# Causal attention in steps of four key blocks of one head, with three score buffers and one PSUM bank for all other products

## The chip, the cores and the metric

One Trainium2 chip, all 8 cores, one program on each. Core c works on batch c // 2 and on one half (512 of 1024 columns, that is 8 of 16 heads) of the output; no core talks to another. The metric is device time in microseconds (us) of the slowest core; lower is better.

## The reference

For each of 4 batches x is 4096 x 1024 in float32. The weights are seeded random, and so is x.

```
xn = (x - mean(x)) / sqrt(var(x) + 1e-5)              # per row
qkv = xn @ qkv_weights                                # 1024 -> 3072
q = heads of qkv[:, 0:1024], 16 heads of 64           # row s, head h
v = heads of qkv[:, 2048:3072]
k = transpose(heads of qkv[:, 1024:2048], (0, 2, 3, 1)).reshape(-1, S, 64)
a = softmax(causal_mask(q @ k.T / 8))                 # per head, 4096 x 4096
s = a @ v
x_scale = max(abs(xn), 1e-6) / 127 ; x_q = round(xn / x_scale)
g = silu((x_q @ weight_q.T) * x_scale * weight_scale + bias)
out = x + s * g
```

The key matrix is a 64 x 4096 array read again as 4096 x 64: key j is made of 64 values of channel j // 64, taken from 64 rows of x in a row. So every key needs rows from a stripe of the whole sequence, and no score can start before the K product has gone over all 4096 rows. V and Q keep their rows.

## The kernel before

x is worked on in 32 blocks of 128 rows, and in 8 chunks of 512 query rows. An order for all engines is written once by the class `Plan` as a list of events, and each engine's program walks that list and takes the events that concern it; so each engine runs its instructions in list order, and semaphores join them.

**First part** (`first_part`). For each block i: `load` (SP, 512 KB, four buffers `xst`), `stats` (VectorE bn_stats and bn_aggr, then three small GpSimd operations for `rstd` and `nmr`), `norm` (ScalarE writes the normalised block `xnb`), `tr` (TensorE transposes it into a `pm` bank, VectorE copies it to `xnT`), `kk` (the K product, 32 matmuls of 256 columns into `sT`, two at a time on the two column halves of the array), `scat` (VectorE casts the K product into `kT`, at the stride that the reference's reshape asks for) and `vv` (the V product, 8 matmuls of 512 columns into one bank of `O`, evacuated by ScalarE into `v_aug`, which has a 65th column of ones per head for the row sums). On VectorE the copy of block i+1 stands ahead of the statistics of block i+3. The load of `Wv` is started by GpSimd at the start, V is four blocks behind K.

**Second part** (`second_part`). The unit of attention is one key block for a pair of heads: `sc` (TensorE, two matmuls of 64 x 512, head 0 of the pair on the lower 64 partitions and head 1 on the upper 64, into one of two `sT` buffers of two banks), one exponential of 1024 columns on ScalarE into one of seven `eT`, and `av` (TensorE, eight matmuls of 65 columns whose weights are 128 x 128 pieces of `eT`, into `O`, two banks, one per head). There are 576 units, chunks from 7 down to 0, four pairs per chunk. A unit on the diagonal is narrower (1024, 768, 512, 256 columns) and is masked by VectorE (`mk`). `av` is three to five units behind `sc`. At the end of a pair `norm_o` (reciprocal and multiply, VectorE) empties `O`, `out` multiplies by the gate (VectorE), GpSimd adds the residual, and SP stores. The score of unit u waits for the exponential of unit u-2.

Between units the planner lays the other products into the TensorE queue, one matmul at a time, at a pace (`pace`) set by due times: `q` (Q of a chunk and pair, 8 matmuls of 512), `xt` (8 transposes of the quantised block) and `f` (the int8 product, 8 matmuls of 512). Their results use the two `pm` banks in turn and are evacuated by VectorE; behind `f` come a GpSimd addition, a tanh on ScalarE (`th`) and a VectorE product (`gm`). `xt` is fed by `pl` (SP), `pn` (GpSimd), `pm` and `pq` (VectorE).

PSUM has 8 banks: `sT` 2 x 2, `O` 2, `pm` 2.

Of the kernel before, what the change touches and what calls it, by code (L numbers as in the profile page):

```python
# [14 lines left out]
D = 1024  # L15
DL = 512
NPAIR = 4
# [6 lines left out]
NE = 7  # L24
VLAG = 4
LAG, HOLD = 3, 2


class Plan:
# [3 lines left out]

    def __init__(self, NT, NC):
        self.NT, self.NC = NT, NC  # L40
        self.seq = []
        CH = list(range(NC - 1, -1, -1))
        self.units = [(c, P, jb) for c in CH for P in range(NPAIR) for jb in range(4 * c + 4)]
        self.group = {(c, P): n for n, (c, P) in enumerate((c, P) for c in CH for P in range(NPAIR))}
# [4 lines left out]
        for e in self.seq:  # L49
            kind = e[0]  # L50
            if kind in ("q", "f") and e[-1] < 7:
                continue
            key = e[:-1] if kind in ("q", "f") else e
            for name in (kind,) + (("bank",) if kind in ("q", "f", "xt") else ()):
                self.place[name, key] = count.get(name, 0)
                count[name] = count.get(name, 0) + 1
        self.ngroup = len(self.group)
# [702 lines left out]
```

## Time and profile before

| | |
|---|---|
| median of 2 runs | 709.46 us (708.05 to 710.88) |
| the profiled execution, its own time | 709.56 us |
| its span, slowest core | 708.0 us (cores 703.9 to 708.0) |
| granted TensorE clock, mean | 0.984 to 0.987 of 2.4 GHz on all cores |
| PE busy | 646.6 us, 91% |
| ScalarE (ACT) busy | 578.4 us, 82% |
| VectorE (DVE) busy | 370.1 us, 52% |
| GpSimd (POOL) busy | 162.3 us, 23% |
| exponentials | 576, 503.3 us |
| HBM read and written | 49.32 MB and 8.39 MB |

The page is one execution on the slowest core. PE is the matmul side of TensorE and PEld its weight loads; matmuls are pipelined, so that a stretch that shows PE busy throughout need not be full. The span is 1.56 us shorter than the time of the same execution. Where start times of neighbouring rows are compared, it is the distance from start to start (the pitch) that counts, as durations overlap.

### The profile page before, as it was taken

Reading aid. Unit: us, or ns where it says so; the run is one execution under the profiler, and the core shown is the slowest. Engines: PE = TensorE matmul, PEld = TensorE weight load, DVE = VectorE, ACT = ScalarE, POOL = GpSimd, SP = SyncE. Lnnn points to the kernel's source line nnn. Section 1 sums busy time; section 2 is a strip of 40 time slices with the busy share of each in tenths; the row PEclk is TensorE's granted clock in tenths of the full one; section 3 lists DMA queues with packets and bytes.
Section 4 is the critical chain, followed back from the end, with each engine's and each line's share of the span. In section 5 each row is a group of like instructions: output and inputs, shape, how many; then the busy total and the mean of one; then the engine's idle time right before and its main releaser. Section 6 shows DMA issues by size and latency. Waiting matters only on the chain.

```text
span 708.0 us, 20162 instructions; the slowest of 8 cores (703.9 to 708.0 us)
## 1 busy us (share of the span) xinstructions
PE 646.6 (91%) x7680; PEld 349.6 (49%) x7680; DVE 370.1 (52%) x737; ACT 578.4 (82%) x675; POOL 162.3 (23%) x204
## 2 busy tenths in 40 slices
PE   1799999999999999999999999999999999999984
PEld 0657667754444444444444444444444444444442
DVE  2756666734744543443444454445455455555666
ACT  3334444428899999999999999999999999999993
POOL 3332222311311221211211212132221112222223
PEclk9999999999999999999999999999999999999995
DMA  8949335111120211203203220222222222142224
GB/s 256 219 93 292 128 130 199 33 47 55 51 91 3 90 28 65 62 1 91 62 1 91 62 60 3 91 62 61 61 62 62 60 62 62 31 121 60 51 73 119
DMA packets 47741, 57.43 MB, mean 81 GB/s; under 512 B 2336, under 2 KB 38176, under 8 KB 47648
## 3 DMA queue, kind: packets, MB, share of 16 engines
q1 hardware_dynamic: 44096, 52.44, 24.0%
q0 software_dynamic: 3120, 3.15, 3.0%
q8 instruction: 64, 1.05, 0.6%
q10 hardware_dynamic: 432, 0.56, 0.2%
q14 instruction: 29, 0.24, 0.1%
HBM read 49.32 MB, written 8.39 MB: 82 GB/s over the span
## 4 chain that ended last, share of the span: by engine, by line
PE 44%; ACT 39%; issue 9%; DMA 4%; DVE 2%; POOL 0%; SPq 0%; POOLq 0%; ACTq 0%; DVEq 0%
ACT eT L562 37%; PE sT L662 10%; PE O L681 10%; PE O L614 8%; PE sT L600 7%; DMA Wv<-wv 3%; PE pm L634 3%; PE pm L646 3%; ACT th L556 2%; PE pm L585 2%; DMA w8s<-wk 2%; PE pm L623 1%; DVE eT L510 1%; DVE on L520 0%; DVE on L528 0%
## 5 line engine op out<-in xcount | busy, mean ns | idle before, releaser
L562 ACT ACTIVATE eT<-sT 128x1024 bf16<-128x1024 f32 (+1 forms) x576 | 503.3, 973 | 21.9 <-PE sT L662 18.0
L681 PE MATMUL O<-v_aug,eT 128*128 128x65 bf16 x4224 | 220.2, 196 | 6.2 <-DVE eT L510 3.4
L681 PEld LDWEIGHTS O<-v_aug,eT 128*128 128x128 bf16 x4224 | 158.3, 98 | 113.8 <-issue 108.5
L662 PE MATMUL sT<-xnT,kT 64*128 64x512 bf16 (+3 forms) x896 | 167.0, 366 | 22.1 <-ACT eT L562 17.2
L662 PEld LDWEIGHTS sT<-xnT,kT 64*128 64x128 bf16 x896 | 49.1, 93 | 120.9 <-issue 114.3
L646 PE MATMUL pm<-w8s,xqT 128*128 128x512 bf16 x256 | 92.4, 381 | 0.9 <-DVE xqT L481 0.9
L634 PE MATMUL pm<-xnT,Wq 128*128 128x512 bf16 x256 | 90.7, 381 | 0.0
L430 POOL TENSOR_TENSOR outs<-on,xres 128x512 f32<-128x512 f32 x32 | 41.3, 1289 | 213.3 <-DVE on L528 213.3
L551 ACT ACTIVATE v_aug<-O 128x512 bf16<-128x512 f32 x32 | 19.2, 600 | 69.3 <-PE O L614 69.3
L422 POOL TENSOR_TENSOR z<-z,biaB 128x512 f32<-128x512 f32 x32 | 40.8, 1275 | 151.7 <-DVE z L495 151.6
L510 DVE TENSOR_TENSOR eT<-eT,keep 128x256 bf16<-128x256 bf16 x128 | 46.3, 379 | 46.3 <-ACT eT L562 44.6
L495 DVE SCALAR_TENSOR_TENSOR z<-pm,xsc,wscB 128x512 f32<-128x512 f32 x32 | 24.0, 749 | 79.1 <-PE pm L646 78.6
L600 PE MATMUL sT<-Wk,xnT 128*64 128x256 bf16 x1024 | 63.7, 279 | 1.3 <-DVE xnT L448 1.3
L614 PE MATMUL O<-Wv,xnT 128*128 128x512 bf16 x256 | 62.1, 388 | 2.2 <-DMA Wv<-wv 2.2
L417 POOL TENSOR_SCALAR x<-x,rstd,nmr 128x1024 f32<-128x1024 f32 x32 | 40.2, 1255 | 78.0 <-DMA x<-x 78.0
L600 PEld LDWEIGHTS sT<-Wk,xnT 128*64 128x64 bf16 x1024 | 54.8, 112 | 5.2 <-issue 2.0
L546 ACT ACTIVATE xnb<-xst,nmr,rstd 128x1024 bf16<-128x1024 f32 x32 | 39.6, 1239 | 18.2 <-POOL nmr L411 15.2
L662 PE MATMUL sT<-qlast,kT 64*128 64x512 bf16 (+3 forms) x256 | 48.7, 374 | 4.7 <-ACT eT L562 4.0
L486 DVE TENSOR_SCALAR xnT<-pm 128x512 bf16<-128x512 f32 x28 | 19.3, 690 | 59.8 <-PE pm L634 59.8
L440 DVE BATCH_NORM_STATS2 bnst<-xst 128x6 f32<-128x512 f32 x64 | 40.9, 680 | 11.6 <-DMA xst<-x 11.6
L448 DVE COPY xnT<-pm 128x1024 bf16<-128x1024 bf16 x32 | 22.0, 689 | 40.1 <-PE pm L585 39.8
L461 DVE TENSOR_REDUCE amx<-x 128x1 f32<-128x1024 f32 x32 | 38.7, 1209 | 0.9 <-POOL x L417 0.9
(44 smaller groups left out, 416.5 us busy)
## 6 DMA issues: line engine op xcount, KB each, us to landing
xst<-x SPq DMA_DIRECT2D x32, 512.0 KB, 4.7
x<-x SPq DMA_DIRECT2D x32, 512.0 KB, 4.3
xres<-xr SPq DMA_DIRECT2D x32, 256.0 KB, 4.3
out<-outs SPq DMA_DIRECT2D x32, 256.0 KB, 2.6
Wq<-wk SPq DMA_DIRECT2D x2, 512.0 KB, 7.7
w8s<-wk SPq DMA_DIRECT2D x2, 512.0 KB, 10.4
Wv<-wv POOLq DMA_DIRECT2D x1, 1024.0 KB, 21.1
Wq<-wq POOLq DMA_DIRECT2D x1, 1024.0 KB, 16.9
```

The costliest lines, as they stand in the source:

```text
L417: g.tensor_scalar(x2[n % 2][:], x2[n % 2][:], rstd[:, i:i + 1], nmr[:, i:i + 1], ALU.mult, ALU.add).then_inc(s_pn, 1)
L422: g.tensor_tensor(z1[:], z1[:], biaB[:], ALU.add).then_inc(s_z, 1)
L430: g.tensor_tensor(outs[b][:], on[:], xres[b][:], ALU.add).then_inc(s_res, 1)
L440: v.bn_stats(bnst[:, b, 6 * h:6 * h + 6], xst[i % 4][:, 512 * h:512 * h + 512]).then_inc(s_bn, 1)
L510: v.tensor_tensor(dg, dg, keep[:].unsqueeze(1).to_broadcast([128, 2, 128]), ALU.min).then_inc(s_msk, 1)
L562: a.activation(eT[u % NE][:].rearrange("p (b n) -> p b n", b=2)[:, :, o:512], sT[u % 2][:].rearrange("p (b n) -> p b n", b=2)[:, :, o:512] ...
L600: ins = t.matmul(sT[i % 2][64 * h:64 * h + 64, 256 * m:256 * m + 256], xnT[:, c, k, 128 * j + 64 * m:128 * j + 64 * m + 64], Wkv[:, k, :, ...
L614: ins = t.matmul(vp, xnT[:, c, k, 128 * j:128 * j + 128], Wv[:, k, :], start=(k == 0), stop=(k == 7))
L634: ins = t.matmul(pm[b % 2][:], Wq[:, k, 128 * f:128 * f + 128], xnT[:, c, k, :], start=(k == 0), stop=(k == 7))
L646: ins = t.matmul(pm[b % 2][:], xqT[plan.at("xt", i) % 2][:, k, :], w8s[:, k, :], start=(k == 0), stop=(k == 7))
L662: ins = t.matmul(sT[u % 2][:, 512 * h + o:512 * h + 512], kT[64 * h:64 * h + 64, P, 128 * jb:128 * jb + 128], qT[c][64 * h:64 * h + 64, P, ...
L681: ins = t.matmul(O[:, 512 * h + 65 * it:512 * h + 65 * it + 65], eT[u % NE][:, 512 * h + 128 * it:512 * h + 128 * it + 128], v_aug[:, jb, ...
```

## The change

- The unit of order in the second part is a step: four key blocks (512 keys) of one head, as two units of two key blocks. Even key blocks of a head lie on the lower 64 partitions of `kT`, odd ones on the upper 64. So a unit is again two matmuls of 64 x 512 and one exponential of 1024 columns, and there are again 576 (288 steps). On the diagonal a head has exponentials of 896 and 384 columns in place of a pair's 1024, 768, 512 and 256. The columns of the K weights are reordered on the host for it.
- Both halves now need the same head's queries. `qT` holds the two heads of a pair on the two halves as before, and a copy `qS` with the halves exchanged is made by two DMAs from SP (`swap`, ring of three).
- `O` is one bank (four query blocks of one head), and there are 64 head ends with a `norm_o` each in place of 32 pair ends.
- `sT` has three buffers (6 banks): a score waits for the exponential of unit u-3. `pm` is one bank: `q`, `xt`, `f` and late `V` products wait for the evacuation of the one before. In the first part the transposes use the banks `O` and `pm`.
- In the TensorE queue both units of a step stand together (4 matmuls), then the 16 matmuls of `av` of two steps before, then other products.
- Only 8 of 32 V products (`va`, `vae`) are left in the first part, after every second block from 17 on, into the third `sT` buffer. 24 (`vv`) are laid between steps and evacuated by VectorE.
- `scat` goes from VectorE to ScalarE. The load of `Wv` is started at block 5 and that of `Wq` at block 12 (before: at the start, and at block 6).
- Chunks go 2, 3, 4, 5, 6, 7, 1, 0; the `f` work of chunks 1 and 0 is laid beside chunk 7.
- `on` has three buffers; the residual is added in place and stored from there. `eT` has six buffers.

Cut to its core:

```
-NE = 7
-VLAG = 4
-LAG, HOLD = 3, 2
+NE = 6
+NON = 3
+NQS = 3
+LAG = 2
+QAHEAD = 4
+NV1 = 8
+ORDER = (2, 3, 4, 5, 6, 7, 1, 0)
+GATE_AT = {1: 2, 0: 3}
...
-    sT = [ps(f"sT{i}", [128, 1024], F32) for i in range(2)]
-    O = ps("O", [128, 1024], F32)
-    pm = [ps(f"pm{i}", [128, 512], F32) for i in range(2)]
+    sT = [ps(f"sT{i}", [128, 1024], F32) for i in range(3)]
+    O = ps("O", [128, 512], F32)
+    pm = ps("pm", [128, 512], F32)
+    trb = [O, pm]
...
+            elif e[0] == "swap":
+                c, P = e[1:]
+                m = plan.pair[c, P]
+                s.wait_ge(s_free, plan.bank("q", c, P) + 1)
+                if m >= NQS:
+                    s.wait_ge(s_sc, 2 * final[m - NQS] + 2)
+                for o in (0, 64):
+                    s.dma_start(out=qS[m % NQS][o:o + 64, :],
+                                in_=qT[c][64 - o:128 - o, P, :]).then_inc(s_swap[m % NQS], 16)
...
+            elif e[0] == "scat":
+                i = e[1]
+                kd = kT[:].rearrange("p h t (e m) -> p (h t e) m", m=G)
+                a.wait_ge(s_k, i + 1)
+                a.activation(kd[:, :, 2 * i:2 * i + 2], sT[i % 2][:, 0:512].rearrange(
+                    "p (m n) -> p n m", m=2), AF.Copy).then_inc(s_sca, 1)
...
         def bank_free(b):
-            if b >= 2:
-                t.wait_ge(s_free, b - 1)
+            if b:
+                t.wait_ge(s_free, b)
             else:
-                t.wait_ge(s_xT, NT - 1 + b)
+                t.wait_ge(s_xT, NT)
...
+                for unit in (0, 1):
+                    u = 2 * n + unit
+                    if u >= 3 and u - 2 > exps:
+                        t.wait_ge(s_exp, u - 2)
+                        exps = u - 2
+                    for up in (1, 0):
+                        at, q0 = half(s == c, 2 * unit + up)
+                        rhs = own if up == h % 2 else other
+                        ins = t.matmul(sT[u % 3][:, at:at + 512 - q0],
+                                       kT[64 * up:64 * up + 64, h, 2 * s + unit, :],
+                                       rhs[64 * up:64 * up + 64, q0:512], start=True, stop=True)
+                    ins.then_inc(s_sc, 1)
```

TensorE's queue in the first part, between blocks 16 and 19 (L585 and L623 are the transposes, L600 and L638 the K product, L614 and L651 the V product; the line numbers are those of each kernel). Before:

```order
L585 MATMUL pm1<-idb_s,xnb1 128x128 x8
L600 MATMUL sT0<-Wk,xnT 64x256 x32
L614 MATMUL O<-Wv,xnT 128x512 x8
L585 MATMUL pm0<-idb_s,xnb0 128x128 x8
L600 MATMUL sT1<-Wk,xnT 64x256 x32
L614 MATMUL O<-Wv,xnT 128x512 x8
```

And changed:

```order
L623 MATMUL O<-idb_s,xnb0 128x128 x8
L638 MATMUL sT1<-Wk,xnT 64x256 x32
L651 MATMUL sT2<-Wv,xnT 128x512 x8
L623 MATMUL pm<-idb_s,xnb1 128x128 x8
L638 MATMUL sT0<-Wk,xnT 64x256 x32
L623 MATMUL O<-idb_s,xnb0 128x128 x8
```

A V product stands behind every second block, and behind none of the first 17, in place of every one. On VectorE in the first part, one block of each kernel. Before:

```order
L448 COPY xnT<-pm 128x8x128
L455 CAST kT<-sT 128x256x2
L440 BN_STATS bnst<-xst 128x6 x2
L443 BN_AGGR mv<-bnst 128x2
L448 COPY xnT<-pm 128x8x128
```

And changed:

```order
L481 COPY xnT<-O 128x8x128
L473 BN_STATS bnst<-xst 128x6 x2
L476 BN_AGGR mv<-bnst 128x2
L481 COPY xnT<-pm 128x8x128
L473 BN_STATS bnst<-xst 128x6 x2
```

The cast of the K product, which stood between the copy and the statistics, is gone from this queue. TensorE's queue at the start of the second part of the changed kernel (L720 scores, L682 Q, L662 late V, L745 `av`):

```order
L720 MATMUL sT0<-qS0,kT 128x512
L720 MATMUL sT0<-qfirst,kT 128x512
L720 MATMUL sT1<-qS0,kT 128x512
L720 MATMUL sT1<-qfirst,kT 128x512
L682 MATMUL pm<-xnT,Wq 128x512 x8
L662 MATMUL pm<-Wv,xnT 128x512 x7
L720 MATMUL sT2<-qS0,kT 128x512
L720 MATMUL sT2<-qfirst,kT 128x512
L720 MATMUL sT0<-qS0,kT 128x512
L720 MATMUL sT0<-qfirst,kT 128x512
L662 MATMUL pm<-Wv,xnT 128x512 x15
```

Here 30 matmuls of other products follow the first two steps; a group of eight ends with an evacuation of `pm` on which the next group waits. Later, in the middle of the program, the same queue (L694 is the int8 product) reads:

```order
L720 MATMUL sT2<-xnT,kT 128x512
L720 MATMUL sT2<-qS1,kT 128x512
L720 MATMUL sT0<-xnT,kT 128x512
L720 MATMUL sT0<-qS1,kT 128x512
L745 MATMUL O<-v_aug,eT4 128x65 x8
L745 MATMUL O<-v_aug,eT5 128x65 x8
L694 MATMUL pm<-w8s,xqT1 128x512 x2
```

where before a unit's two scores, the eight `av` matmuls and one or two others took turns: the changes between 64-row and 128-row matmuls are halved.

## Rows read from the trace of the kernel before

**Rows 1.** Windows: stretch, its length, busy us (x) PE PEld DVE ACT POOL, PE clock, DMA share, GB/s

```profile
27.00:29.00 2.00, 0.56 (x12) 0.28 (x6) 1.75 (x4) 1.19 (x1) 0.54 (x2) 1.00 1.11 263
...
37.00:39.00 2.00, 2.00 (x6) 0.72 (x5) 0.00 (x0) 0.00 (x0) 0.78 (x2) 0.50 0.64 248
...
75.00:100.00 25.00, 25.00 (x296) 17.52 (x292) 16.26 (x32) 11.17 (x13) 6.39 (x18) 1.00 0.38 128
...
200.00:250.00 50.00, 48.04 (x593) 23.89 (x592) 22.74 (x46) 49.51 (x57) 10.04 (x8) 1.00 0.21 65
```

**Rows 2.** Timeline, TensorE in the first part: start, length, engine, line, operation, count

```profile
79.66 1.90 PE L614 MATMUL O<-Wv,xnT 128*128 128x512 bf16 x8
...
81.94 1.94 PE L600 MATMUL sT<-Wk,xnT 128*64 128x256 bf16 x32
...
83.81 1.90 PE L614 MATMUL O<-Wv,xnT 128*128 128x512 bf16 x8
```

**Rows 3.** Timeline of the first blocks

```profile
18.94 3.62 PE L600 MATMUL sT<-Wk,xnT 128*64 128x256 bf16 x32 [1.29 <-DVE xnT L448]
...
27.26 1.28 DVE L440 BATCH_NORM_STATS2 bnst<-xst 128x6 f32<-128x512 f32 x2
...
31.87 0.61 PE L585 MATMUL pm<-idb_s,xnb 128*128 128x128 bf16 x8 [0.21 <-ACT xnb L546]
32.41 1.94 PE L600 MATMUL sT<-Wk,xnT 128*64 128x256 bf16 x32
```

**Rows 4.** The page, GB/s that the DMA engines moved, in 40 slices of 17.7 us

```profile
GB/s 256 219 93 292 128 130 199 33 47 55 51 91 3 90 28 65 62 1 91 62 1 91 62 60 3 91 62 61 61 62 62 60 62 62 31 121 60 51 73 119
```

**Rows 5.** Groups by line and form: count, busy, mean ns, idle before

```profile
L562 ACT ACTIVATE eT<-sT 128x1024 bf16<-128x1024 f32 x480 | 452.7, 1043 | 19.7 <-PE sT L662 16.4
...
L562 ACT ACTIVATE eT<-sT 128x256 bf16<-128x256 f32 x32 | 12.3, 385 | 1.5 <-PE sT L662 1.1
```

**Rows 6.** Groups by line, evacuations of 512 columns

```profile
L455 DVE CAST kT<-sT 128x512 bf16<-128x512 f32 x32 | 21.8, 682 | 0.2 <-PE sT L600 0.2
...
L486 DVE TENSOR_SCALAR xnT<-pm 128x512 bf16<-128x512 f32 x28 | 19.3, 690 | 59.8 <-PE pm L634 59.8
...
L551 ACT ACTIVATE v_aug<-O 128x512 bf16<-128x512 f32 x32 | 19.2, 600 | 69.3 <-PE O L614 69.3
```

**Rows 7.** Timeline, ScalarE in the steady second part

```profile
299.15 0.62 ACT L556 ACTIVATE th<-z 128x512 f32<-128x512 f32 x1
299.67 12.72 ACT L562 ACTIVATE eT<-sT 128x1024 bf16<-128x1024 f32 x14
```

**Rows 8.** Timeline, TensorE in the steady second part

```profile
301.75 0.39 PE L662 MATMUL sT<-xnT,kT 64*128 64x512 bf16 x2
...
302.07 0.42 PE L681 MATMUL O<-v_aug,eT 128*128 128x65 bf16 x8
...
302.32 0.38 PE L634 MATMUL pm<-xnT,Wq 128*128 128x512 bf16 x1
...
302.66 0.39 PE L662 MATMUL sT<-xnT,kT 64*128 64x512 bf16 x2
```

**Rows 9.** Timeline, longer runs of one kind of matmul on TensorE

```profile
166.99 0.66 PE L681 MATMUL O<-v_aug,eT 128*128 128x65 bf16 x16
...
167.48 0.60 PE L634 MATMUL pm<-xnT,Wq 128*128 128x512 bf16 x2
...
168.01 0.39 PE L662 MATMUL sT<-qlast,kT 64*128 64x512 bf16 x2
```

**Rows 10.** Timeline near the end, two units' scores together

```profile
687.75 0.56 PE L662 MATMUL sT<-xnT,kT 64*128 64x512 bf16 x4 [0.97 <-ACT eT L562]
...
688.24 0.81 PE L681 MATMUL O<-v_aug,eT 128*128 128x65 bf16 x14
```

**Rows 11.** First scores and last exponentials

```profile
158.90 0.39 PE L662 MATMUL sT<-qlast,kT 64*128 64x512 bf16 x2
...
697.54 1.05 ACT L562 ACTIVATE eT<-sT 128x512 bf16<-128x512 f32 x2 [0.45 <-PE sT L662]
```

More of the change, by code:

```diff
@@ L115, in steps @@
[L115 to L128 removed]
+        index = self.index
@@ L164, in step, with blocked @@
             if e[0] == "q" and e[-1] == 7:
-                have.add(e[:-1])
+                have.add(e[1:3])
+                seq.append(("swap",) + e[1:3])
+            if e[0] == "vv" and e[-1] == 7:
+                stored.add(e[1])
             if e[0] == "f" and e[-1] == 7:
-                later.append((now["u"] + 4, ("th", e[1])))
+                later.append((now["u"] + 2, ("th", e[1])))
+        def blocked():
+            e = steps[now["n"]]["e"]
+            if e[0] != "q":
+                return False
+            m = self.pair[e[1:3]]
+            return m >= NQS and final[m - NQS] > now["u"]
         def pace(u):
@@ L171, in pace @@
             for s in steps[now["n"]:]:
[L172 removed]
+                while v < s["by"] and v < N:
                     r += room[v]
@@ L177, in pace @@
             return most
-        def av(u):
-            c, P, jb = units[u]
-            if u == NU - 1 and jb >= 4 * c:
-                seq.append(("mk", u))
-            seq.append(("av", u))
-            if jb == 4 * c + 3:
-                n = self.group[c, P]
-                seq.append(("norm_o", n))
-                while any(4 * c + j not in gated for j in range(4)):
-                    if later:
-                        due(later[0][0])
-                    else:
-                        step()
-                seq.append(("out", n))
@@ L194, in second_part, with ready, leave, av @@
-        pend = []
-        for _ in range(9):
-            step()
+        def ready(m):
+            c = order[m][0]
+            return all(4 * c + j in gated for j in range(4))
+        def leave(m):
+            while not ready(m):
+                if later:
+                    due(later[0][0])
+                else:
+                    step()
+            waiting.remove(m)
+            seq.append(("out", m))
+        def av(n):
+            c, h, s = its[n]
+            m = self.pair[c, h // 2]
+            while any(i not in stored for i in range(4 * s, 4 * s + 4)):
+                step()
+            seq.append(("av", n))
+            if s == c:
+                if h % 2 == 0:
+                    while waiting and waiting[0] <= m - NON:
+                        leave(waiting[0])
+                seq.append(("norm_o", self.group[c, h]))
+                if h % 2 == 1:
+                    waiting.append(m)
@@ L227, in build_program @@
     plan = Plan(NT, NC)
-    units = plan.units
-    NG = plan.ngroup
-    chunk_pair = {n: cp for cp, n in plan.group.items()}
+    its = plan.its
+    NI = len(its)
+    NP = len(plan.pair)
+    order = {m: cp for cp, m in plan.pair.items()}
+    heads = {g: ch for ch, g in plan.group.items()}
     nc = bass.Bass("TRN2", target_bir_lowering=False)
@@ L689, in build_program @@
     prepared = [e[1] for e in plan.seq if e[0] == "pq"]
-    ends = [max(u for u, (c, P, jb) in enumerate(units) if (c, P) == chunk_pair[n]) for n in range(NG)]
     with nc.Block() as block:
```

416 lines of the change are left out of this document (217 added, 199 removed).

## The prediction

> **What bounds the kernel now.** The page's busy shares (the table above) show PE at 91% and ScalarE at 82%: neither bounds the whole, so I cut the span into stretches. In the first part (19 to 159 us) PE is busy without a break at full clock while ScalarE works 11.17 of 25 us and VectorE 16.26 [rows 1]. From one V product to the next it is 83.81 - 79.66 = 4.15 us per block [rows 2]; the transposes take 0.54 of it (31.87 to 32.41 [rows 3]), the K product 1.87 (81.94 to 83.81), and the V product, 8 matmuls of 512 columns, the other 1.74. So the first part is TensorE's work: 32 blocks.
>
> In the second part ScalarE works 49.51 of 50 us [rows 1]. Fourteen exponentials in a row take 12.72 us, 0.909 each, and a tanh takes 0.52 from start to start [rows 7]. With (1043 - 385) / 768 = 0.857 ns per column [rows 5], narrower ones have pitches of 0.69, 0.47 and 0.25 us for 768, 512 and 256 columns. Sum: 480 x 0.909 + 32 x 1.41 + 32 x 0.52 = 498 us. The second part lasts 539.7 us, from 158.90 to 698.6 [rows 11], so 42 us are lost, at the start, at the end and where PE comes late. PE is nearly as full: a unit is score to `av` 0.32, `av` to product 0.25, one product matmul and back to the scores 0.34, 0.91 together [rows 8]; two product matmuls with the way back are 0.53 [rows 9]. So a unit costs about 0.32 + 0.25 + 0.10 + 0.215 n, and the products (504 matmuls and 32 transpose groups worth 2.5 each, 584) make n just 1: 576 x 0.67 + 584 x 0.215 = 511, less some 20 for narrow diagonal units, 491 us.
>
> **First part, changed.** (a) 24 V products leave: -24 x 1.74 = -41.8 us if PE stays the bound. It does not for the first 17 blocks, where none is left and PE has only 2.41 us per block. What is late next is the loop through VectorE's queue order: statistics of block n start at 27.26, its transposes at 31.87 (4.61 later) [rows 3], then 0.54, a signal and a copy of 0.6 until the statistics of n+2 may start: 5.85 us for two blocks, 2.93 each. With the cast gone from that queue I take 2.93 for 13 blocks (4 to 17) in place of 4.15. (b) Transfers: these blocks ask for 0.52 MB each and the late `Wv`, `Wq` and `w8` for 4.7 MB more, some 270 GB/s over 45 us; slices of 256 and 292 GB/s were reached [rows 4]. I add 3 us (0 if hidden, 8 if the x loads get half). (c) From block 17 on, two blocks need 2 x 2.41 + 1.74 = 6.56 us of PE, over the loop's 5.85: PE bounds again. K of block 4 starts near 31.6 (32.41 less the cast and signals), K of block 17 at 31.6 + 13 x 2.93 + 3 = 72.7, it and its V product end at 76.3; then 14 x 2.41 + 7 x 1.74 + 1.7 for the Q product = 47.6, and 1 for jitter. The first score comes at about 125 us, against 158.90: **-34**. With PE alone as the bound it is 115; with 3.4 us per block and a scatter of 1.2 us on ScalarE at each of 30 blocks it is 143.
>
> The scatter moves to ScalarE, which this trace does not show. The nearest rows are 0.60 us for ScalarE's 512 columns into `v_aug` and 0.682 for VectorE's cast with the very stride, hardly different from 0.690 for a packed one [rows 6]. I take 0.65; ScalarE then has 1.2 + 0.65 of 2.93 us and stays under the bound. The Trainium skill (SBUF — State Buffer, section "Door 1: The DMA port swizzle") speaks against it: accesses that cross to a new 16-byte line each time pay a penalty, and here every pair of bf16 values lies in another line. The 0.682 us do not show that penalty on VectorE; if ScalarE paid double, the result would be the upper case above.
>
> **Second part, changed.** (d) ScalarE: the exponentials keep their number and columns; a diagonal step has pitches of 0.80 + 0.36 = 1.16, a pair of heads 2.32 as before. 0 us. The tanh is kept, and the 24 V evacuations lay in the first part. Floor 498. (e) PE per step: four score matmuls to `av` 0.49 (687.75 to 688.24 [rows 10], where the clock may already have been falling) to 0.53, against 2 x 0.32; 16 `av` matmuls 0.49 (166.99 to 167.48 [rows 9]), against 2 x 0.25; one way back of 0.10 in place of two. So 1.12 + 0.215 n, where two units before cost 1.34 + 0.215 n: -63 us of PE's queue over 288 steps, which only pays where PE is late. (f) 192 matmuls of V are added: +41 us of PE. PE's sum: 288 x 1.12 + 776 x 0.215 - 20 = 470, under ScalarE's 498. (g) But the load is uneven. By the order's counts chunk 2 has 126 product matmuls in 24 steps, chunk 3 104 in 32, chunks 4 to 7 107, 115, 126 and 155 in 40, 48, 56 and 64. PE and ScalarE by chunk: 52 and 40 us; 56 and 55; 65 and 70; 76 and 84; 87 and 99; 103 and 117; chunk 1 23 and 24. The cover of V's 41 us is ScalarE's surplus, and chunk 2 has none. (h) One `pm` bank: a group behind another waits for an evacuation of 0.69 [rows 6] and two signals, 0.95 us in all. Where a step's scores and `av` stand between (about 1.0), that is hidden; in the first four steps five groups stand close together, +6; over the rest of chunk 2 and chunk 3 I put 5 more, as VectorE, with some 44 us of work in each, is late at times. Chunk 2: 58, chunk 3: 61. (i) Chunks 4 to 7: ScalarE's 370 and 1.5% (ends of heads: `norm_o` needs about 1.0 us with the next head's scores and products in front of its `av`): 375. Three score buffers leave ScalarE two exponentials, 1.8 us, while PE does 0.49 + 0.215 n. (j) Chunk 1: 26. Chunk 0 goes by a chain per head, `av`, reciprocal, product, `av`, some 1.6 us: 13. Sum 58 + 61 + 375 + 26 + 13 = **533**, against 539.7. (k) `swap`: two small DMAs per pair, four steps (7 us) ahead, on an SP queue that also waits for residual additions; 0 here, up to 1 us per pair in the last eight if late. (l) The end: 9.4 us from last exponential to the end of the span before, 8 now, as half a head's division is left.
>
> **Sum** against the profiled execution: 125 + 533 + 8 = 666 us of span, plus the 1.6 us by which the time exceeds the span (709.56 and 708.0; the median shown, 709.46, is the same): **667 us**. Bounds: 115 + 515 + 8 + 2 = 640 with everything hidden, 143 + 550 + 10 + 2 = 705 with all dear ends.
>
> **Rivals.** (1) The first part gives back half: first score at 140 or later, by a slow strided scatter, by transfers, or by TensorE's clock. The PE would now idle 0.5 us in each 2.93. For it: after the wait for `Wv` at 36 us the granted clock was 0.50 [rows 1], and a K product at the half clock took 3.62 us, not 1.94 [rows 3]. Against: from 27 to 29 us PE worked 0.56 of 2 us and the clock was still 1.00 [rows 1]. Time 667 + 16 = 683. [...] (2) PE becomes the bound of the early chunks more widely: evacuations late by 0.5 us each over the 119 groups, a third of it hidden: 533 + 25 to 560, time 692. (3) Slower than before, by one mechanism: the single banks. 119 groups in `pm` and 64 head ends in `O` each make PE wait. PE has 533 - 470 = 63 us of slack; to reach 724 us another 57 must come, 120 / 183 = 0.66 us per wait on average, nearly the whole 0.95 bare. For it: VectorE's queue has pieces of 1.2 us (the maximum over a block) and masks that wait for ScalarE. Against: groups are mostly split by scores and `av`, 1.0 us. It decides above 0.66. (4) Better: copies and transfers all hidden, PE the bound in the first part, chunk 2 at its floor: about 645. (5) The change does not do what it says, because PE's waits merely move: the first part's gain comes back in full at the V products in the second; time 700 to 709. PE's floor of 470 against 498 speaks against it.
>
> **Chances and range.** Forecast (650 to 681) 0.57; rival 1 0.13; rival 2 0.10; rival 3 0.04; rival 4 0.11; rival 5 0.05. The range takes in 4, 1 and 2: 645 to 694. Faster by over 2% (under 695.3; 2% is about what a measurement of this kernel can tell): 0.89; same 0.07; slower 0.04.
>
> **What would show it.** First score near 125 us, K products 2.9 us apart up to block 17 and 6.6 per two blocks behind it, clock 1.00 there; a scatter on ScalarE of 0.6 to 0.7 us; exponentials 0.909 apart from chunk 4 on, ScalarE over 97% there; chunk 2 the only stretch with ScalarE under 80%; four scores to `av` 0.5 us. It is wrong if ScalarE idles in chunks 4 to 7 while PE waits for VectorE at `pm` or `O`, or if blocks in the first part take over 3.4 us.

## The result, and the profile after

| | before | after |
|---|---|---|
| median | 708.09 us (10 runs, 707.13 to 711.41) | 718.08 us (11 runs, 713.95 to 720.55) |
| ratio to before, 95% interval | | 1.0133 [1.0108, 1.0158] |
| span of the profiled execution, slowest core | 708.0 us | 717.9 us (cores 708.4 to 717.9) |
| PE busy | 646.6 us | 613.7 us |
| granted TensorE clock, mean | 0.984 to 0.987 | 0.964 to 0.976 |

The kernel became 1.3% slower, where 6% faster was forecast. TensorE works 33 us less, as the change intends, and takes 10 us longer. From the page of the changed kernel: the DMA rate in 40 slices of 17.9 us, and the group of the exponentials.

```profile
GB/s 252 161 170 189 271 135 90 63 64 53 1 102 120 46 8 135 82 46 26 94 99 54 1 82 52 83 53 2 62 84 92 68 82 90 74 32 17 64 107 126
...
L602 ACT ACTIVATE eT<-sT 128x1024 bf16<-128x1024 f32 (+1 forms) x576 | 500.8, 1019 | 60.8 <-PE sT L720 59.7
```

The exponentials take as long as before (500.8 and 503.3 us), but ScalarE now waits 59.7 us for scores, where it waited 18.0 us over all widths before (16.4 of them in the wide form [rows 5]). The fifth slice of the DMA rate (72 to 90 us, 271 GB/s) holds the loads of `Wq` and `w8`, which were moved there (issued at 63 to 65 us); that of `Wv` now starts at 39.6. For a ledger I took the start of each of the 576 exponentials from ScalarE's timeline, cut them by chunk, and called idle what exceeds the pitches of undisturbed exponentials, which lie within 0.01 us of the prediction's (0.905 us for 1024 columns, 0.79, 0.69, 0.47, 0.37 and 0.25 for 896, 768, 512, 384 and 256, 0.52 for a tanh). Each cell is the chunk's duration and, behind the stroke, the idle time in it.

| us | first exp. | chunks 2 + 3 | chunks 4 to 7 | chunks 1 + 0 | last exp. to end | span |
|---|---|---|---|---|---|---|
| before | 159.4 | 101.6 / 8.1 | 396.1 / 27.5 | 41.1 / 7.3 | 9.8 | 708.0 |
| forecast | 125.6 | 119 | 375 | 39 | 8 | 666 |
| after | 135.6 | 141.2 / 46.1 | 387.1 / 19.0 | 44.0 / 11.3 | 10.0 | 717.9 |
| after less forecast | +10 | +22 | +12 | +5 | +2 | +52 |

The same stretches as windows (135 to 207 is chunk 2, 207 to 277 chunk 3; the last three lines are chunks 4, 6 and 7); columns as in [rows 1].

```profile
80.00:85.00 5.00, 4.14 (x38) 3.43 (x40) 2.62 (x6) 2.45 (x3) 1.58 (x5) 0.50 1.23 347
135.00:150.00 15.00, 11.21 (x68) 4.21 (x68) 2.77 (x4) 5.67 (x7) 2.38 (x2) 1.00 0.32 97
150.00:165.00 15.00, 13.54 (x162) 6.27 (x160) 11.96 (x29) 11.69 (x14) 1.19 (x1) 1.00 0.22 60
165.00:180.00 15.00, 11.11 (x118) 5.36 (x118) 11.05 (x27) 9.58 (x13) 3.71 (x3) 0.84 0.14 48
180.00:195.00 15.00, 11.33 (x116) 4.74 (x114) 6.64 (x15) 10.23 (x13) 2.66 (x2) 0.93 0.00 1
195.00:207.00 12.00, 10.42 (x96) 4.45 (x98) 5.56 (x11) 6.37 (x8) 3.79 (x3) 0.86 0.42 122
207.00:277.00 70.00, 61.31 (x728) 28.93 (x725) 39.24 (x85) 57.44 (x69) 15.55 (x12) 0.95 0.24 69
277.00:350.00 73.00, 68.79 (x881) 34.02 (x877) 38.73 (x83) 70.98 (x84) 15.83 (x12) 1.00 0.23 67
...
438.00:542.00 104.00, 94.17 (x1224) 47.40 (x1221) 46.38 (x101) 99.73 (x117) 17.54 (x15) 0.98 0.21 64
542.00:665.00 123.00, 110.06 (x1450) 56.58 (x1447) 75.90 (x145) 119.48 (x142) 32.71 (x26) 0.99 0.20 62
```

In chunk 2 no engine is full: from 165 to 180 PE works 11.11 of 15 us, VectorE 11.05 and ScalarE 9.58. That is a chain, not a bound by one engine. Its links, from the timeline of all engines in that window:

```profile
170.50 1.21 DVE L488 TENSOR_REDUCE amx<-x 128x1 f32<-128x1024 f32 x1
...
171.92 0.38 PE L720 MATMUL sT<-qS,kT 64*128 64x512 bf16 x1
...
172.41 0.15 DVE L495 TENSOR_SCALAR qinv<-qinv 128x1 f32<-128x1 f32 x1
172.52 0.49 DVE L541 TENSOR_TENSOR eT<-eT,keep 128x256 bf16<-128x256 bf16 x2
172.93 0.69 DVE L531 SCALAR_TENSOR_TENSOR xnT<-th,z 128x512 bf16<-128x512 f32 x1
...
173.16 0.47 PE L745 MATMUL O<-v_aug,eT 128*128 128x65 bf16 x10 [0.86 <-DVE eT L541]
173.73 0.75 DVE L526 SCALAR_TENSOR_TENSOR z<-pm,xsc,wscB 128x512 f32<-128x512 f32 x1
...
174.74 0.69 PE L672 MATMUL pm<-idb_s,xqb 128*128 128x128 bf16 x8 [1.11 <-DVE z L526]
175.53 0.69 DVE L508 COPY xqT<-pm 128x1024 bf16<-128x1024 bf16 x1 [0.43 <-PE pm L672]
...
176.37 1.44 PE L694 MATMUL pm<-w8s,xqT 128*128 128x512 bf16 x3 [0.94 <-DVE xqT L508]
...
177.74 0.50 PE L720 MATMUL sT<-qS,kT 64*128 64x384 bf16 x1
...
178.44 1.30 ACT L602 ACTIVATE eT<-sT 128x896 bf16<-128x896 f32 x2 [4.27 <-PE sT L720]
```

Read it from the top. The maximum over a block and its small followers hold VectorE until 172.5; the mask that `av` needs stands behind them, and PE waits 0.86 us for it. The gate's product and then the evacuation of `pm` (L526) stand behind the mask, so the transposes wait 1.11 us for the only `pm` bank; the int8 product waits 0.94 for their copy. The next scores stand behind all of it in TensorE's queue and come at 177.74, 5.8 us after the last ones (171.92), and ScalarE waits 4.27 us with three score buffers empty. The three int8 matmuls took 1.44 us, the pace of the half clock: three of them had taken 0.81 at the full one (170.95, shown further down). The clock fell at 175 us in the middle of this chain, behind waits none of which is longer than 1.11 us. Windows of 2 us in the same place:

```profile
172.00:174.00 2.00, 0.76 (x14) 0.37 (x10) 1.70 (x7) 2.00 (x3) 0.00 (x0) 1.00 0.00 0
174.00:176.00 2.00, 0.69 (x8) 0.46 (x8) 1.46 (x4) 0.17 (x1) 1.26 (x1) 0.78 0.03 8
176.00:178.00 2.00, 1.63 (x5) 0.42 (x7) 1.58 (x3) 0.00 (x0) 0.00 (x0) 0.50 0.00 0
```

The first four steps, which the prediction spoke of (timeline, 134 to 142 us):

```profile
135.59 1.94 ACT L602 ACTIVATE eT<-sT 128x1024 bf16<-128x1024 f32 x2
137.48 0.69 DVE L513 TENSOR_SCALAR qfirst<-pm 128x512 bf16<-128x512 f32 x1 [5.38 <-PE pm L682]
...
138.31 1.67 PE L662 MATMUL pm<-Wv,xnT 128*128 128x512 bf16 x7 [0.95 <-DVE qfirst L513]
...
140.41 1.94 ACT L602 ACTIVATE eT<-sT 128x1024 bf16<-128x1024 f32 x2 [2.89 <-PE sT L720]
```

Fifteen matmuls of other products (eight Q, seven V), with the evacuation between them, keep the second step's scores back, and ScalarE waits 2.89 us; by the starts of the exponentials it is idle 10.0 us over the first four steps, where the forecast had 6.

In the first part, TensorE around its three long gaps, and behind them VectorE's wait that led to the third:

```profile
43.66 0.61 PE L623 MATMUL O<-idb_s,xnb 128*128 128x128 bf16 x8 [2.53 <-ACT xnb L578]
44.20 1.94 PE L638 MATMUL sT<-Wk,xnT 128*64 128x256 bf16 x32
...
58.37 0.61 PE L623 MATMUL O<-idb_s,xnb 128*128 128x128 bf16 x8 [3.56 <-ACT xnb L578]
58.90 3.50 PE L638 MATMUL sT<-Wk,xnT 128*64 128x256 bf16 x32
...
80.86 1.01 PE L623 MATMUL O<-idb_s,xnb 128*128 128x128 bf16 x8 [4.12 <-ACT xnb L578]
81.80 3.62 PE L638 MATMUL sT<-Wk,xnT 128*64 128x256 bf16 x32
...
88.12 1.94 PE L638 MATMUL sT<-Wk,xnT 128*64 128x256 bf16 x32
...
94.69 1.94 PE L638 MATMUL sT<-Wk,xnT 128*64 128x256 bf16 x32
```

```profile
76.25 1.29 DVE L473 BATCH_NORM_STATS2 bnst<-xst 128x6 f32<-128x512 f32 x2 [4.08 <-DMA xst<-x]
```

The K product at 81.80 is block 17's (that of block 4 stood at 32.53). Statistics waited 4.08 us for their rows of x; PE then waited 4.12 us, and the next K product ran at the half clock, 3.62 us in place of 1.94; the window from 80 to 85 us above has a granted clock of 0.50, at 347 GB/s. The second gap, too, stands behind a wait for rows of x (2.43 us, at 53.75). The first has another cause:

```profile
37.53 0.21 DVE L476 BATCH_NORM_AGGREGATE mv<-bnst 128x2 f32<-128x12 f32 x1
...
39.59 1.12 POOL L429 DMA_DIRECT2D Wv<-wv  x1 [2.41 <-issue]
40.79 0.24 POOL L439 TENSOR_SCALAR vpe<-mv 128x1 f32<-128x1 f32 x1
```

VectorE has this block's statistics ready at 37.7, but GpSimd, which makes `rstd` and `nmr` of them, starts only at 40.79: the load of `Wv`, now at block 5, stands ahead in its queue and holds it from 37.2 to 40.7. The normalised block, and with it the transposes at 43.66, come that much later.

### The profile page after: what moved, and what is told of

It is laid out like the page before. It is cut to its first block, busy times and chain, and to the rows that moved or that the text cites. A ratio compares the mean times of both kernels' runs of the same rounds, so it can differ in the third digit from the quotient of the medians.

```text
span 717.9 us, 20389 instructions; the slowest of 8 cores (708.4 to 717.9 us)
## 1 busy us (share of the span) xinstructions
PE 613.7 (85%) x7680; PEld 332.0 (46%) x7680; DVE 378.0 (53%) x793; ACT 576.2 (80%) x683; POOL 161.9 (23%) x204
## 4 chain that ended last, share of the span: by engine, by line
PE 54%; ACT 13%; issue 11%; DVE 11%; DMA 7%; POOL 2%; SPq 1%; DVEq 0%; POOLq 0%; ACTq 0%
PE sT L720 14%; PE O L745 13%; ACT eT L602 12%; PE pm L662 6%; PE sT L638 5%; PE pm L694 5%; DMA xst<-x 5%; PE pm L682 5%; PE pm L672 2%; PE sT L651 2%; DMA x<-x 2%; DVE amx L488 1%; DVE on L552 1%; DVE xnT L513 1%; ACT th L594 1%
## 5 line engine op out<-in xcount | busy, mean ns | idle before, releaser
L602 ACT ACTIVATE eT<-sT 128x1024 bf16<-128x1024 f32 (+1 forms) x576 | 500.8, 1019 | 60.8 <-PE sT L720 59.7
L745 PEld LDWEIGHTS O<-v_aug,eT 128*128 128x128 bf16 x4224 | 147.5, 99 | 109.1 <-issue 107.0
L745 PE MATMUL O<-v_aug,eT 128*128 128x65 bf16 x4224 | 181.8, 196 | 16.0 <-DVE on L552 8.8
L720 PE MATMUL sT<-qS,kT 64*128 64x512 bf16 (+1 forms) x576 | 181.6, 371 | 6.9 <-ACT eT L602 5.9
L720 PE MATMUL sT<-xnT,kT 64*128 64x512 bf16 (+3 forms) x528 | 167.5, 370 | 11.6 <-ACT eT L602 9.8
L458 POOL TENSOR_TENSOR z<-z,biaB 128x512 f32<-128x512 f32 x32 | 41.4, 1295 | 174.4 <-DVE z L526 169.1
L463 POOL TENSOR_TENSOR on<-on,xres 128x512 f32<-128x512 f32 x32 | 41.6, 1301 | 159.4 <-DVE on L560 156.7
L682 PE MATMUL pm<-xnT,Wq 128*128 128x512 bf16 x256 | 71.5, 386 | 6.0 <-DVE v_aug L517 4.1
L720 PEld LDWEIGHTS sT<-qS,kT 64*128 64x128 bf16 x576 | 42.8, 93 | 71.6 <-issue 69.5
L694 PE MATMUL pm<-w8s,xqT 128*128 128x512 bf16 x256 | 73.3, 391 | 2.6 <-DVE xqT L508 2.6
L720 PEld LDWEIGHTS sT<-xnT,kT 64*128 64x128 bf16 x528 | 40.2, 93 | 70.0 <-issue 65.8
L638 PE MATMUL sT<-Wk,xnT 128*64 128x256 bf16 x1024 | 67.6, 289 | 2.1 <-DVE xnT L481 2.1
L662 PE MATMUL pm<-Wv,xnT 128*128 128x512 bf16 x192 | 52.9, 384 | 10.2 <-DVE v_aug L517 5.4
L638 PEld LDWEIGHTS sT<-Wk,xnT 128*64 128x64 bf16 x1024 | 57.3, 116 | 7.3 <-issue 3.2
L526 DVE SCALAR_TENSOR_TENSOR z<-pm,xsc,wscB 128x512 f32<-128x512 f32 x32 | 24.0, 749 | 27.6 <-PE pm L694 27.1
L531 DVE SCALAR_TENSOR_TENSOR xnT<-th,z 128x512 bf16<-128x512 f32 x32 | 22.1, 691 | 30.5 <-ACT th L594 30.3
L517 DVE CAST v_aug<-pm 128x512 bf16<-128x512 f32 x24 | 16.6, 693 | 40.6 <-PE pm L662 40.5
```

The lines of the kernel that those rows point to most:

```text
L458: g.tensor_tensor(z1[:], z1[:], biaB[:], ALU.add).then_inc(s_z, 1)
L463: g.tensor_tensor(on[m % NON][:], on[m % NON][:], xres[m % 2][:], ALU.add).then_inc(s_res, 1)
L602: a.activation(eT[u % NE][:, span], sT[u % 3][:, span], AF.Exp).then_inc(s_exp, 1)
L638: ins = t.matmul(sT[i % 2][64 * h:64 * h + 64, 256 * m:256 * m + 256], xnT[:, c, k, 128 * j + 64 * m:128 * j + 64 * m + 64], Wk[:, k, 256 ...
L662: ins = t.matmul(pm[:], xnT[:, i // 4, k, 128 * (i % 4):128 * (i % 4) + 128], Wv[:, k, :], start=(k == 0), stop=(k == 7))
L682: ins = t.matmul(pm[:], Wq[:, k, 128 * P:128 * P + 128], xnT[:, c, k, :], start=(k == 0), stop=(k == 7))
```

## The experiments

Two theories at the start: (A) the cost is the V work that was moved into short, dense chunks; (B) it is the single `pm` bank. Two came with the traces: (C) VectorE's queue in order holds masks and evacuations behind long operations; (D) the ascending order of chunks puts the densest ones first. Ratios are to the kernel before, measured beside each; chunk times are of the profiled execution's slowest core unless it is said otherwise.

**All V back in the first part** (one per block, four behind K, weight loads as before):

```
-NV1 = 8
+NV1 = 32
-        early = {NT - 1 - 2 * (NV1 - 1 - j): j for j in range(NV1)}
+        vat = {i: [i - 4] for i in range(4, 28)}
+        vat.update({28 + n: [24 + 2 * n, 25 + 2 * n] for n in range(4)})
```

> All 32 V products back in the first part (one per block, four blocks behind K, two per block over the last four; Wv loaded at the start, Wq at block 6, as before the change), everything else of the change kept. In the changed kernel ScalarE stands idle 31.5 us in chunk 2 and 14.6 us in chunk 3 of the second part, 30 us in the six others together. Theory A (the late V products, laid into the two chunks where TensorE is fullest, each ending in an evacuation on which the single bank waits, make most of these 46 us): first score 161 us in place of 135, idle in chunk 2 about 12 and in chunk 3 about 3, time 718 + 26 - 31 = 713 us. Theory B (the single pm bank costs the same for each group of products, whatever it computes; 8 of 32 groups of the two chunks are V): idle falls by a quarter, 12 us, time 732.

Measured: 725.93 us, 1.0232 [1.0212, 1.0252]. Theory A had 713 here and B 732, so neither is all of it. Moving V, with the loads, gained 8 us (725.93 to 718.08), and the rest of the change alone lost 16. By the ledger against before (span 724.2): first exponential 164.7 (+5.3), chunks 2 + 3 121.0 / 25.9 (+19.4), chunks 4 to 7 386.3 (-9.8), chunks 1 + 0 42.2 (+1.1). What is left of the change (steps, third score buffer, single banks, order) gains in the long chunks and costs twice that in the two short ones; this run does not take its parts asunder.

**Half of V back**, V of block j behind block 16 + j (`NV1 = 16`):

> 16 V products in the first part, one behind each of blocks 16 to 31, so that chunks 2 and 3 need none of the late ones; loads as in the changed kernel. First part +14 us (8 x 1.74), first score near 149. Theory A: idle of ScalarE in chunks 2 and 3 from 46 to about 15, time 718 + 14 - 31 = 701 us. Theory B: 46 to 34, time 720.

Measured: 710.54 us, 1.0005 [0.9982, 1.0028]. First exponential 149.1, chunks 2 + 3 121.6 / 26.5. The result lies between the two theories again (701 and 720). Postponing 16 V products takes 15.6 us off the first part and costs next to nothing, and the kernel's order says why: only two of the sixteen stand in chunk 3 and none in chunk 2, the rest in chunks 4 to 6, which take 387.1 us in place of 386.3. The next 8 take another 13.5 off; all eight stand in chunks 2 and 3, which take 19.6 us more. Of these, 13.8 are the work itself (an estimate: 64 matmuls at 0.215 us), the rest waits. That is the bend: what matters is into which chunk a product is postponed. This kernel is the base of the next ones.

**The weight loads moved** (all 24 late V kept; `Wv` at the start, `Wq` and `w8` at block 18):

```
-            if i == 5:
-                add(("wv",))
-            if i == 12:
+            if i == 18:
```

> Only the two weight loads are moved: Wv started at the beginning (before: at block 5), Wq and w8 at block 18 (before: at block 12), where TensorE bounds the first part. In the changed kernel K of block 17 started at 81.8 us where the prediction had 72.7; waits for x loads of 2.4 and 4.1 us stand there, and two K products at the half clock. If these transfers are the cause, K of block 17 starts near 75 and the time is 711 us. If the loop through VectorE's queue alone sets the pace, nothing changes: 718.

Measured: 715.12 us, 1.0083 [1.0055, 1.0112]: 3 us better, not the 7 that were expected, and the interval touches that of the changed kernel. From K of block 4 to K of block 17 it takes 41.4 us in place of 47.1 (mean of the eight cores), but on the slowest core a wait of 3.03 us for rows of x is left (at 61.8), and PE waits 3.82 us behind it. No load of `Wv`, `Wq` or `w8` runs there; the two loads of scale and bias, started at 50 us in both kernels, may be its cause, which no run shows. On top of sixteen V in the first part:

> Sixteen V inside the first part and both weight loads moved, chunks in ascending order. It splits what the run of the descending order changed against v16 into its two parts, the loads (a few us: the later V kernel gained 3 us of 718 from them) and the order. If the order does most of it (theory D), this run stands at 709 to 711 us, ratio about 1.00; if the loads did it, at 706 to 707, ratio 0.996, the same as with the other order, and chunks 2 and 3 cost the same wherever they stand.

Measured: 706.03 us, 0.9948 [0.993, 0.9966], 4.5 us better. In its trace K products stand even where no rows are late:

```profile
53.94 1.94 PE L636 MATMUL sT<-Wk,xnT 128*64 128x256 bf16 x32
56.83 1.94 PE L636 MATMUL sT<-Wk,xnT 128*64 128x256 bf16 x32
59.87 1.94 PE L636 MATMUL sT<-Wk,xnT 128*64 128x256 bf16 x32
```

5.93 us for two blocks, so the loop of 2.93 per block is real. It is not kept throughout: from block 4 to 17 this kernel needs 43.6 us, 3.35 per block.

**Three `pm` banks, two score buffers** (`sT` 2, `pm` 3; late V kept):

```
-    sT = [ps(f"sT{i}", [128, 1024], F32) for i in range(3)]
+    sT = [ps(f"sT{i}", [128, 1024], F32) for i in range(2)]
-    pm = ps("pm", [128, 512], F32)
+    pm = [ps(f"pm{i}", [128, 512], F32) for i in range(3)]
```

> Score buffers and product banks exchanged: two score buffers (the score of unit u waits for the exponential of unit u-2, as before the change) and three pm banks, so that a group of products waits for the evacuation of the third last in place of the last. Theory B (single bank): idle of ScalarE in chunks 2 and 3 from 46 to about 26, chunks 4 to 7 lose 4 us more for the missing score buffer, time about 702. Theory A in its pure form (too much TensorE work in the two chunks, banks play no part): idle there stays, time 718 to 725.

Measured: 739.58 us, 1.0423 [1.0385, 1.0462], where theory B had expected 702. Chunks 2 + 3 lose 32.9 in place of 46.1, so the single bank is a part of their loss; chunks 4 to 7 take 414.5 / 46.4 in place of 387.1 / 19.0. The waits between scores and exponentials of this kernel:

```profile
ACT eT L602 <- PE sT L720: 64.7, 116, 3.8
PE sT L720 <- ACT eT L602: 56.9, 152, 0.6
```

With four scores in a block and two buffers, the second pair of scores waits for ScalarE and holds up `av` (56.9 us, against 15.6 with three). In chunks 4 to 7 the third buffer is worth 27 us or more where steps have two units; it can't be traded for `pm` banks.

**VectorE relieved** (base: half of V back). The row maximum is taken over 64 of 1024 columns, so x is scaled by another number than the reference's; nothing else differs.

```
-                v.reduce_max(amx[:, col], x2[n % 2][:], AX.X, apply_absolute_value=True).then_inc(s_pmx, 1)
+                v.reduce_max(amx[:, col], x2[n % 2][:, 0:64], AX.X, apply_absolute_value=True).then_inc(s_pmx, 1)
```

> As v16, but the row maximum of the quantisation is taken over the first 64 columns only, so that the output differs; it takes some 1.1 us off VectorE's queue 32 times, and nothing off any other engine. In v16 ScalarE stands idle 17.4 us in chunk 2 and 9.1 us in chunk 3. Theory C (VectorE's queue in program order: the mask on which `av` waits and the evacuation on which the single bank waits stand behind the maximum): idle in chunks 2 and 3 falls from 26 to about 15, time -11 us against v16 (ratio about 0.985). If TensorE's own sum of work sets these chunks, nothing changes (ratio 1.00).

Measured: 700.57 us, 0.9864 [0.9842, 0.9885], 10 us under its base. One operation of 1.21 us, 32 times, became 0.21, on an engine that is busy half of the time:

```profile
L488 DVE TENSOR_REDUCE amx<-x 128x1 f32<-128x64 f32 x32 | 6.7, 210 | 13.6 <-POOL x L451 13.6
```

ScalarE's wait for scores fell from 40.7 to 31.9 us; 5.3 us of the gain lie in chunks 2 + 3 and 5.2 in 4 to 7 (4.8 and 4.5 as means of the eight cores). The 11 us of theory C came, and not in the short chunks alone.

**Steps end with a whole group** (same base): the planner always stops a step's products behind the last matmul of a group, so that no group starts behind another's end in the same step and the evacuation lies beside the next scores.

```
-                if (s["e"][0] == "xt" or s["e"][-1] == 7) and credit < 3.0:
+                if s["e"][0] == "xt" or s["e"][-1] == 7:
```

> As v16, but the planner always ends a step's products behind the last matmul of a group, so that no group waits for the evacuation of another within one step. Theory B (bare waits at the single bank): idle in chunks 2 and 3 from 26 to about 15, time -10 us against v16. Theory C (VectorE late by its own queue) leaves more than half of it: -4 us.

Measured: 710.49 us, 1.0018 [0.9997, 1.0039]; its base 710.54. No effect, where B had expected 10 us and C 4. The run is a weak test of B: in the base's order only three groups start behind the end of another within a step (in the changed kernel 11, nine of them in chunk 2).

**Descending order** (half of V back, loads moved, chunks 4, 5, 6, 7, 3, 2, 1, 0):

> As v16 with both weight loads moved (Wv at the start, Wq at block 18), and the chunks in the order 4, 5, 6, 7, 3, 2, 1, 0. The short chunks 2 and 3, in which each step has most products, come where the pace can do their products ahead. Four late V products fall into the first five steps. Theory D (the ascending order puts the densest chunks first, with no time to work ahead): the 26 us of idle in chunks 2 and 3 fall to about 9, chunk 4 gets about 10 in place of 4, the loads give 3: time about 697 us. If the loss belongs to the short chunks wherever they stand (heads of few steps), the time stays at 707.

Measured: 706.77 us, 0.9964 [0.9947, 0.9982]. This was expected to be 10 us better than it is, and beside the ascending kernel with the same loads (706.03, above) the order has no effect: chunks 3 + 2, now late, take 122.7 / 27.5, and stood at 122.2 / 27.1 as 2 + 3. The descending order also brings six late V products into chunk 4 (four in the ascending one), which loses 9.2 us, and the next run, with two there, has chunks 3 + 2 at 122.3 / 27.2. Theory D falls: these chunks cost the same wherever they stand.

**Twenty V in the first part**, otherwise as the last (V of block j behind block 12 + j):

> As start4, with 20 V products in the first part, one behind each of blocks 12 to 31, so that chunk 4 has none in its first steps. First part +7 us at most (4 x 1.74) against start4, less where TensorE waited for VectorE's loop there; the first five steps 5 us shorter. About the same as start4, 696 to 699 us.

Measured: 702.73 us, 0.9900 [0.9873, 0.9927]. First exponential 142.9, against 139.6, and chunk 4 lost 2.1 in place of 9.2. It was expected at 696 to 699. This one beats the kernel before by 1.0%.

**The rounding on GpSimd.** Both of VectorE's two rounding operations of a block moved to GpSimd, on the base with half of V back and on the last kernel:

```
+            elif e[0] == "pq":   # in pool_program, out of vector_program
...
+                g.tensor_scalar(x2[n % 2][:], x2[n % 2][:], qinv[:, i:i + 1], MAGIC,
+                                ALU.mult, ALU.add).then_inc(s_pq1, 1)
...
+                g.tensor_scalar_add(xqb[:], x2[n % 2][:], -MAGIC).then_inc(s_pq, 1)
```

> v16 with the rounding of the prepared blocks (two operations per block, 0.82 and about 0.77 us, 32 blocks of which most lie beside attention) on GpSimd instead of VectorE. Theory C (VectorE's queue in order holds masks and evacuations behind long operations): some 1.6 us of each block leave VectorE in every step that prepares one, in chunks 2 and 3 a step of 4.5 us has about one such block, so half of what the narrower row maximum gave: -4 to -6 us, 704 to 706 us, ratio 0.993. Rival (the two operations are on the chain of a block, whoever does them, and GpSimd needs about 1.2 us for each, with VectorE slowed while both work): no change or up to 5 us more, 710 to 715.

> Twenty V in the first part, loads moved, the chunks of 80 to 128 columns first, and the rounding on GpSimd. Theory C: as much off as in v16pool, so 697 to 699 us, ratio 0.984, the best of the kernels that compute the whole. Rival: 703 to 708 us.

Measured: 723.20 us, 1.0190 [1.0152, 1.0228], and 714.14 us, 1.0056 [1.002, 1.0092]: 12.7 and 11.4 us over their bases, the way the rival said and by more than its 5 us. The groups of GpSimd and the wait behind them, in the first of the two:

```profile
L461 POOL TENSOR_SCALAR xqb<-x 128x1024 bf16<-128x1024 f32 x32 | 89.5, 2796 | 12.8 <-PE pm L672 6.2 <-POOL x L456 5.9 <-PE pm L694 0.7
...
L456 POOL TENSOR_SCALAR x<-x,qinv 128x1024 f32<-128x1024 f32 x32 | 37.6, 1174 | 2.9 <-DVE qinv L504 2.9
```

```profile
PE pm L672 <- POOL xqb L461: 7.3, 10, 1.6
```

The operation that writes bf16 takes 2.80 us there, 2.4 times the one that writes float32, and 3.5 times VectorE's 0.79 (L504 in the changed kernel). PE waits for it inside a block of the queue, 7.3 us in all; where the rest of the 12 us goes was not taken apart. The next run moves the float32 one alone.

**One of the two on GpSimd**, three steps ahead of the other (base: twenty V):

```
-                for ahead, kind in ((24, "pl"), (18, "pn"), (14, "pm"), (8, "pq")):
+                for ahead, kind in ((24, "pl"), (18, "pn"), (14, "pm"), (11, "pr"), (8, "pq")):
```

with `pr`, the multiplication and addition, on GpSimd, and `pq`, the subtraction, on VectorE.

> The kernel with twenty V in the first part, with only the first of the two rounding operations on GpSimd (three steps ahead of the second, which stays on VectorE). In the run with both there, the one that writes 16-bit numbers took 2.80 us on GpSimd where VectorE needs 0.79, the other 1.17 where VectorE needs 0.97; so what was lost there is put down to the long one: the products that transpose a block wait for it. If so, this version keeps 0.97 us x 32 off VectorE without that wait: under theory C -3 to -6 us, 697 to 700 us against 703, ratio 0.983. Rival: any move to GpSimd costs, since GpSimd's work lengthens VectorE's or makes the ends of a block later: 705 to 710 us, ratio 0.995 or above.

Measured: 699.29 us, 0.9846 [0.9817, 0.9875], the best of all that compute the whole, 3.4 us under its base, in the range that theory C gave, and 18.8 under the changed kernel; its interval just touches the base's. ScalarE's idle time, as the mean of the eight cores, falls from 49.3 to 46.1 us, 1.9 of it in chunks 4 to 7 and 0.9 in 2 and 3.

```profile
L454 POOL TENSOR_SCALAR x<-x,qinv 128x1024 f32<-128x1024 f32 x32 | 38.3, 1196 | 124.1 <-DVE qinv L504 121.8 <-DMA x<-x 2.3
...
L492 DVE TENSOR_SCALAR xqb<-x 128x1024 bf16<-128x1024 f32 x32 | 32.3, 1009 | 1.5 <-POOL x L454 1.5
```

## Why the prediction was wrong

By its steps, against the ledger.

- **(a) to (c), first part: sign right, 10 of 34 us missed, by step (b).** The step took transfers at 3 us and the issue of a load from GpSimd's queue, in the middle of the loop, at nothing. From block 17 to the first score the forecast was 52.3 us (125 less 72.7) and 53.1 passed (81.80 to 134.93), with the two blocks 6.6 apart of step (c). The loop of 2.93 was right too (2.97 in the kernel with moved loads, where no rows are late). From block 4 to 17 the changed kernel needs 49.3 us, 11.2 more than 13 x 2.93 and 3.79 per block, over the 3.4 that the prediction had named as the sign of being wrong. There are three long gaps: one behind GpSimd, held by the issue of `Wv`, and two behind late rows of x. Moving the loads, with the same bytes, gave back 3 to 4.5 us; some waits for rows stayed, and their cause is open.
- **Rival 1** named the clock, and it did fall: after waits of 3.56 and 4.12 us the next K products took 3.50 and 3.62 us, after the wait of 2.53 us 1.94. The Trainium skill (TensorE: Matmul & The Clock Gate, section "HAM oscillation — how this bites in real kernels") describes a kernel whose TensorE is throttled again during each wait for a transfer and starts the next piece at the lower clock; the waits of 3.56 and 4.12 us agree with it. In the first part the short gaps of the loop left the clock whole, as the forecast argued. That does not carry over to the second part: in chunk 2 the clock fell at 175 us behind waits of 0.86 and 1.11 us, with PE busy 1.45 of the 4 us from 172 to 176.
- **The scatter on ScalarE** took 0.600 us, forecast 0.65; rows below. The penalty for crossing lines that the Trainium skill (SBUF — State Buffer, section "Door 1: The DMA port swizzle") warned of is not to be seen in it: packed writes into `v_aug` took 0.60 [rows 6].

```profile
L584 ACT ACTIVATE kT<-sT 128x512 bf16<-128x512 f32 x32 | 19.2, 600 | 18.7 <-PE sT L638 18.6
```

- **(d) held** (pitch 0.905, columns as before). **(e) held**: four scores to `av` 0.54 us, 16 `av` 0.50, here in chunk 2 (timeline, 169 to 180 us).

```profile
169.91 0.39 PE L720 MATMUL sT<-qS,kT 64*128 64x512 bf16 x1
...
170.45 0.67 PE L745 MATMUL O<-v_aug,eT 128*128 128x65 bf16 x16
...
170.95 0.81 PE L694 MATMUL pm<-w8s,xqT 128*128 128x512 bf16 x3
```

- **(f), (g), (h), the main miss: +22 us in chunks 2 and 3.** PE's own work there was about as forecast (57.6 busy of 72 us in chunk 2, for a bound of 52). The step that failed is (h): 11 us for one bank over both chunks, where 33 were lost above the 108 us of (g). ScalarE's idle time in the two chunks was to be 24 us (119 less 40 and 55) and was 46. Step (h) priced a wait at `pm` as 0.95 us of evacuation, to be hidden behind one step's scores and `av`. The chain above shows what it is instead: mask, gate, evacuation, transposes, copy and product follow one another through two queues in order, each with its wait of about 1 us, and VectorE's maximum stands ahead of them. A VectorE "late at times" was put at 5 us for the rest of chunk 2 and chunk 3 together. The runs bound the parts, which overlap: eight late V fewer 19.6 us, three banks 13.2 (with one score buffer less, which works against it), a short maximum 5.3 (on the base with half of V back).
- **(i) chunks 4 to 7: 387 against 375.** The gain was there (idle 27.5 to 19.0), but 1.5% was too small a surcharge; it came to 5%. About a quarter of it goes with VectorE's maximum (5.3 of 19.1 us in the kernel with half of V back). What makes up the rest was not taken apart.
- **(j), (l)**: chunks 1 and 0 44.0 against 39, end 10.0 against 8: in the changed kernel's chunks 1 and 0 PE waits 5.7 us, seven times, for the product that empties `O` at a head's end, of which there are 64 in place of 32 pair ends; before it was 2.4 us, twice. Step (j) had put such a chain into chunk 0 alone, which took 13.6 for 13; chunk 1 took 30.4 for 26. **(k) held**: nothing waits for `qS`.
- **The clock.** Its mean is 0.964 to 0.976 in place of 0.984 to 0.987. In the four windows from 165 to 277 us the shortfall (1 - clock) x length adds up to 8.6 us, all in chunks 2 and 3. No run here takes the clock apart from the waits.

Of the rivals, 5 (waits merely move, 700 to 709) describes best what happened: the first part's gain of 24 us came back, and 10 more, in the chunks that the V products and the single banks made chains of. The reason against it, PE's floor of 470 under 498, was an average over stages, which step (g) had already shown to be uneven; and a floor of one engine says nothing where two engines take turns. Rival 3's threshold of 0.66 us per wait over the whole program was the wrong test: the waits are few, several in a row, and sit in two chunks out of eight.

One thing stays open: with all V in the first part, chunks 2 + 3 still lose 25.9 us, where the kernel before lost 8.1. The banks (13.2 in another setting) and VectorE (5.3) are parts of it; no run gives the single `pm` bank back and keeps three score buffers, as PSUM is full.

## What to carry to other kernels

Price work that is moved by the chunk that receives it: postponing the first sixteen V, into chunks 4 to 6 but for two, gained 15 us; the next eight, into the full chunks 2 and 3, lost 7.5. Where two engines with queues in order feed each other through one buffer, add the links of the chain, with everything that stands ahead of each link in its queue, and do not compare busy sums; shortening one operation of an engine busy half of the time gave 10 us. Put large loads that are needed late behind the stream that is needed now, and look at whose queue issues them: here the issue of one held up GpSimd's small operations for 3 us.

## What the hardware showed that I had not expected

- On GpSimd the same tensor_scalar over 1024 columns takes 1.17 us with float32 written and 2.80 us with bf16 written; on VectorE 0.96 and 0.79 us as means (L499 and L504).
- A read-only row maximum of 1024 float32 columns takes 1.21 us on VectorE, longer than the means of either of these that also write:

```profile
L488 DVE TENSOR_REDUCE amx<-x 128x1 f32<-128x1024 f32 x32 | 38.7, 1211 | 9.1 <-POOL x L451 9.1
L499 DVE TENSOR_SCALAR x<-x,qinv 128x1024 f32<-128x1024 f32 x32 | 30.8, 961 | 0.0
```

- These means mix two kinds. In the changed kernel 28 of the 32 operations of L504 took 0.69 or 0.70 us and four took 1.44 to 1.59; for at least 0.89 us of each of the four GpSimd worked on a tile beside it. With more such work on GpSimd, in the last kernel, the mean of the same subtraction (L492 above) is 1.01 us. The row maximum did not suffer: beside GpSimd it took 1.20 to 1.22 us as alone.
